# Row numbers of the first tiles at the sort's end, layer two's first index in layer one's tail, and register loads ahead of a wait

## The chip, the cores and the metric

The kernel runs on one core of a Trainium2 chip. The metric is the device time of one execution in microseconds. Engines are named as the profile names them: PE (TensorE), DVE (VectorE), ACT (ScalarE), POOL (GpSimd) and SP (SyncE, which here only issues transfers). Each engine's instructions stand as the code writes them, and engines meet at semaphores.

## The reference

Two graph attention layers over 12500 service nodes and 200000 edges plus one loop per node, then a dense layer over 2048 requests:

```python
def gat_conv(x, src, dst, W, att_src, att_dst, bias, heads):
    h = (x @ W).reshape(N, heads, Fout)
    a_s = einsum('nhc,hc->nh', h, att_src); a_d = einsum('nhc,hc->nh', h, att_dst)
    e = leaky_relu(a_s[src] + a_d[dst], 0.2)
    ex = exp(e - segment_max(e, dst)[dst])
    alpha = ex / (segment_sum(ex, dst)[dst] + 1e-16)
    return segment_sum(h[src] * alpha[:, :, None], dst).reshape(N, heads * Fout) + bias
g = elu(gat_conv(service_emb, src, dst, W1, att_src1, att_dst1, b1, heads=2))
g = gat_conv(g, src, dst, W2, att_src2, att_dst2, b2, heads=1)
x = concatenate([user_emb[user_idx], g[context_idx].reshape(2048, -1)], axis=1)   # 2048 x 256
return x @ fc_w + fc_b                                                            # 2048 x 12500
```

All is float32; the graph layers have 64 features a head.

## The kernel before

**The sort.** `weights_and_sort` packs each edge into one 32-bit key (target node, source row) and sorts 128 x 2048 keys with a network of compares on DVE; seven times the array is transposed on PE and back (L390). While it runs, the node table of layer one is made and stored. At the end DVE signals `sorted_keys`, SP writes the keys to memory (L252) and waits for them, and the block ends. A block's end is a barrier: every engine waits until the others are done.

**Layer one.** `sum_messages` works on tiles of 128 sorted edges, 64 tiles to a group, 26 groups. For each tile POOL fetches the 128 source rows of the table with one indirect transfer (L1379), whose row numbers stand in one column of `rows_now`, which holds two groups; the first tile of each group is fetched row by row by SP (L1411). For each group PE transposes the scores (L1435), DVE runs a prelude of some 30 small operations, scans along the sorted edges among them (L1528 to L1593), that makes the softmax exponents, ACT takes the exponentials (L1486, L1487), PE turns the weights (L1449), ACT copies them (L1495, `weights_copied`). Then for each of 64 tiles DVE makes a weighted one-hot matrix (L1620), PE multiplies it with the fetched rows (L1456), and DVE adds the product at the tile's first node in the accumulator `acc` (L1602). The first node of each tile, in `window`, is read into registers 32 at a time by `values_load_multi_w_load_instructions`. POOL may fetch group g + 2 once PE has summed group g (`summed`) and ACT has copied its row numbers (L1491, `rows_copied`). From the fourth group on, a chunk of 512 finished nodes is divided, passed through elu and multiplied with W2 amid each group (`node_updates`), and stored in the table of layer two.

**The index of layer one** (`index_tiles`, handed to `sum_messages` as `meanwhile`) reads the sorted keys back from memory transposed, so that a tile lies across the partitions, in two parts: the first 128 tiles alone (`parts = [(0, 1), ...]`), then twelve blocks of 128 tiles at once. DVE unpacks them (L630 to L650), PE transposes (L612 to L614), and of block 0 DVE writes `rows_now` (L657) and counts up `rows_copied`. `choose_granules` behind it picks those granules of 4 keys that layer two needs.

**The tail of layer one** (`tail_vector`, `tail_tensor`, `tail_scalar`, `tail_sync`): the last two chunks of nodes, one in the bank `ps_node`, one in `ps_sum[0]`: denominators on PE (L1084), `invert` on DVE (L1117, L1120), sums on PE, `divide` and `below` on DVE (L1126, L1132), `parts` on ACT, `elu` on DVE (L1139), the product with W2 on PE (L1106), copies on ACT, stores on SP (L1162).

**Layer two** adds 4 groups of 32 tiles of asked edges. Its first index (`index_asked` with b = 0) stands in a block of its own, `index_asked_first`: 16 operations on DVE (L718 to L740) on the keys that POOL gathered during layer one's last group, then three transposes on PE (L753 to L755), three copies on DVE (L744 to L746), and four transfers of marks by SP (L706). Then layer two's block begins: ACT copies the row numbers (L1477) and POOL fetches. `finish_nodes` and `dense_layer` follow, each a block.

## Time and profile before

| | us |
|---|---|
| median of 3 runs | 3446.54 (3445.03 to 3447.77) |
| the profiled execution | 3446.13, its span 3444.3 |
| busy in the span | PE 2001.0, weight loads 1183.2, DVE 2563.7, ACT 160.4, POOL 1866.8 |
| sort, POOL's first table fetch | 0 to 468.8 |
| layer one, from that fetch to the last add | 468.8 to 2631.3 |
| tail, layer two's first index | 2631.3 to 2660.7 |
| layer two's fetches, its last adds, last nodes | 2660.7 to 2870 |
| dense layer | 2870 to 3444 |

Busy time counts an instruction's own time on its engine. A timeline row gives the start and length in us from the span's beginning; what stands in brackets is how long the engine had been idle before it and which instruction released it. "issue" means that it waited for nothing that the profile shows. A wait row sums such idle times.

### The profile page before, as it was taken

To read this page: it belongs to the slowest core of one execution; us is meant where nothing else is said; L and a number is where in the kernel's file an instruction comes from. 1 tells how busy PE (TensorE), PEld (TensorE's weight loads), DVE (VectorE), ACT (ScalarE), POOL (GpSimd) and SP (SyncE) were. 2 spreads that over 40 slices of the span, in tenths; PEclk is the share of its full clock that TensorE was granted. 3 is DMA by queue.
4 is the path that set the end of the run, shared out by engine and by line. 5 is a ranking of instruction groups with operands and counts; after the bars stand their busy time and mean duration, and the time that the engine had idled before them with its cause. 6 is when DMAs were issued, how large, how long until landed. Compare 5 with 4: busy or idle time off the path is not lost. (4 is left out here: it accounts for less than half of the span.)

```text
span 3444.3 us, 45457 instructions
## 1 busy us (share of the span) xinstructions
PE 2001.0 (58%) x8007; PEld 1183.2 (34%) x8008; DVE 2563.7 (74%) x6024; ACT 160.4 (5%) x434; POOL 1866.8 (54%) x1934
## 2 busy tenths in 40 slices
PE   1221113665666655566666666555565246999999
PEld 1211101222232222223232322222233124888887
DVE  9999987777788877777887788777777355555554
ACT  0000002000000000000000000000000000100000
POOL 1410047777777777777777777777772753300000
PEclk6555555887888877778787788777787567999999
DMA  2100021111112111111111111111110116845544
GB/s 95 41 0 0 0 59 37 30 30 30 31 32 33 31 31 31 31 31 31 31 31 31 31 33 31 32 31 31 31 23 9 28 22 181 228 202 239 232 185 194
DMA packets 114074, 212.14 MB, mean 62 GB/s; under 512 B 67270, under 2 KB 70458, under 8 KB 101238
## 3 DMA queue, kind: packets, MB, share of 16 engines
q0 software_dynamic: 61184, 64.57, 12.7%
q1 hardware_dynamic: 38496, 123.94, 9.3%
q10 hardware_dynamic: 14096, 20.85, 1.8%
q14 instruction: 256, 2.10, 0.2%
q8 instruction: 42, 0.69, 0.1%
HBM read 94.66 MB, written 113.17 MB: 60 GB/s over the span
## 5 line engine op out<-in xcount | busy, mean ns | idle before, releaser
L1379 POOL DMA_INDIRECT layer_fetched<-table,layer_rows_now x1766 | 1707.9, 967 | 608.4 <-issue 535.4
L1456 PE MATMUL layer_ps_sum<-layer_onehot,layer_fetched 128*65 128x256 f32 (+1 forms) x3584 | 1171.0, 433 | 331.5 <-DVE layer_onehot L1620 265.6
L1620 DVE SCALAR_TENSOR_TENSOR layer_onehot<-layer_ps_weights,layer_places_now,layer_weights_now 128x256 f32<-128x256 f32 (+1 forms) x1792 | 821.4, 461 | 35.1 <-issue 34.0
L1456 PEld LDWEIGHTS layer_ps_sum<-layer_onehot,layer_fetched 128*65 128x65 f32 x3584 | 430.2, 152 | 950.6 <-DVE layer_onehot L1620 904.5
L1602 DVE TENSOR_TENSOR graph_acc<-graph_acc,layer_ps_sum 65x256 f32 (+1 forms) x1792 | 711.8, 397 | 48.6 <-PE layer_ps_sum L1456 30.3
L1851 DVE TENSOR_TENSOR dense_results<-dense_ps,dense_fc_b 128x500 f32<-128x500 f32 x400 | 271.3, 678 | 251.1 <-PE dense_ps L1906 251.1
L1906 PE MATMUL dense_ps<-dense_w_high,dense_x_low 128*128 128x500 f32 x800 | 312.4, 390 | 0.0
L1906 PE MATMUL dense_ps<-dense_w_high,dense_x_high 128*128 128x500 f32 x800 | 311.6, 390 | 0.0
L1906 PE MATMUL dense_ps<-dense_w_low,dense_x_high 128*128 128x500 f32 x800 | 311.5, 389 | 0.0
L1435 PE MATMUL layer_ps_scores<-all_ident,layer_fetched 128*64 128x128 f32 (+1 forms) x112 | 29.5, 413 | 314.4 <-DMA layer_fetched<-table,layer_rows_now 314.4
L1532 DVE TENSOR_TENSOR layer_own_loop<-layer_ps_scores,graph_marks 64x256 f32<-64x256 f32 (+1 forms) x30 | 11.9, 398 | 222.2 <-PE layer_ps_scores L1435 222.2
L1906 PEld LDWEIGHTS dense_ps<-dense_w_low,dense_x_high 128*128 128x128 f32 x800 | 150.9, 189 | 30.8
L1906 PEld LDWEIGHTS dense_ps<-dense_w_high,dense_x_high 128*128 128x128 f32 x800 | 150.8, 189 | 30.3
L1906 PEld LDWEIGHTS dense_ps<-dense_w_high,dense_x_low 128*128 128x128 f32 x800 | 150.7, 188 | 30.7 <-DVE dense_x_low L1838 0.2
L390 PE MATMUL sort_turned<-all_ident,sort_key_a 128*128 128x128 f32 x112 | 25.0, 416 | 222.5 <-DVE sort_key_a L532 222.5
L854 POOL IOTA layer_wanted<- 128x34 f32 x1 | 0.2, 178 | 267.9 <-POOLq L133 267.9
L1435 PEld LDWEIGHTS layer_ps_scores<-all_ident,layer_fetched 128*64 128x64 f32 (+1 forms) x112 | 14.8, 158 | 328.4 <-issue 326.5
L293 POOL DMA_INDIRECT all_ranks<-rank_of,sort_idx x48 | 54.3, 1131 | 126.8 <-DMA rank_of<-sort_rank 112.5
L1449 PE MATMUL layer_ps_weights<-all_ident,layer_z 64*128 64x64 f32 (+1 forms) x56 | 12.7, 321 | 167.5 <-ACT layer_z L1487 167.5
L1617 DVE TENSOR_TENSOR graph_acc<-graph_acc,layer_ps_small 65x2 f32 (+1 forms) x30 | 4.6, 154 | 129.7 <-issue 129.7
L390 PEld LDWEIGHTS sort_turned<-all_ident,sort_key_a 128*128 128x128 f32 x112 | 22.7, 225 | 224.7 <-DVE sort_key_a L532 224.7
L1120 DVE RECIPROCAL graph_nodes_now<-graph_nodes_now 128x512 f32<-128x512 f32 x24 | 80.5, 3353 | 0.8
(326 smaller groups left out, 1886.7 us busy)
## 6 DMA issues: line engine op xcount, KB each, us to landing
out<-dense_results SPq DMA_DIRECT2D x80, 1250.0 KB, 4.4
layer_fetched<-table SPq DMA_DIRECT2D x3328, 0.3 KB
layer_fetched<-table,layer_rows_now POOLq DMA_INDIRECT x1766, 2.5
dense_raw<-in_L_rec_fc_w ACTq DMA_DIRECT2D x4, 2500.0 KB, 12.8
dense_fc_b<-in_L_rec_fc_b ACTq DMA_DIRECT2D x5, 1250.0 KB, 13.1
table<-sort_table SPq DMA_DIRECT2D x1, 3369.1 KB
sort_nodes<-in_L_rec_service_emb SPq DMA_DIRECT2D x1, 3125.0 KB
...
```

Of the source, the lines that this page charges most:

```text
L293: nc.gpsimd.indirect_dma_start(keep["ranks"][:, c:c + 1], None, dram["rank_of"], bass.IndirectOffsetOnAxis(ap=idx[:, c:c + 1], axis=0)).th ...
L390: last = nc.tensor.transpose(out, inp, ident[:, :])
L1120: nc.vector.reciprocal(nodes[:, 0, 0:blocks * P], nodes[:, 0, 0:blocks * P]).then_inc(inverted, 1)
L1379: nc.gpsimd.indirect_dma_start(fetched[:, r, :], None, table, bass.IndirectOffsetOnAxis(ap=rows_now[:, r:r + 1], axis=0)).then_inc(landed[ ...
L1435: t = nc.tensor.transpose(ps_scores[:, c, :], fetched[:, tiles, LOADS + c], ident[:, :])
L1449: nc.tensor.transpose(turned_weights[:, h, :], weight[:, h, :], ident[0:rows, 0:rows])
L1456: nc.tensor.matmul(ps_sum[r % SLOTS][0:LOADS, 0:heads * P], fetched[:, half * rows + r, 0:LOADS], onehot[:, r % SLOTS].rearrange("p h c -> ...
L1532: mine.did(v.tensor_tensor(own_loop[:, :, :], ps_scores[:, heads:both, :], marks[:, 2, at_marks, :].to_broadcast([rows, heads, P]), ALU.add))
L1602: v.tensor_tensor(to, to, ps_sum[q % SLOTS][0:LOADS, 0:heads * P].rearrange("p (h c) -> p h c", h=heads), ALU.add).then_inc(added, 1)
L1620: v.scalar_tensor_tensor(out=onehot[:, r % SLOTS, :, :], in0=lane_close.unsqueeze(1).to_broadcast([P, heads, P]), scalar=places_now[:, r:r ...
L1851: v.tensor_tensor(results[:, t % ring, piece(s)], ps[s][:, 0:cols], fc_b[:, slot, piece(s)], ALU.add).then_inc(biased, 1)
L1906: q = nc.tensor.matmul(ps[s][:, 0:cols], a[:, k, own], b[:, slot, k, piece(s)], start=(n == 0), stop=(n == len(terms) - 1))
```

## The change

There are three edits.

1. In the sort's block, once the keys are sorted, PE transposes the first 8 partitions of `key_a`, 16 times 8 x 128, into one bank, and DVE unpacks the 128 x 128 keys there (into pieces of `key_b`) and writes `rows_now`, which now belongs to `keep` and outlives the block. `index_tiles` unpacks all thirteen blocks in one part and no longer writes `rows_now`; block 0's row transpose falls away. POOL counts `rows_copied` up itself.
2. `index_asked` is cut into `fields` (6 operations), `places` (10) and `copies` (3), and `sync` into `sync_marks` and `marks_landed`. For b = 0 they stand in layer one's tail: `fields` ahead of `invert`, `places` ahead of `divide`, `copies` behind `elu`; PE's three transposes behind the products, into `ps_sum[1]`; SP's marks ahead of the stores, and the wait for them behind. The block `index_asked_first` is gone. DVE waits for the gathered keys itself (`keys2_in`).
3. In the group loop DVE loads the first 32 registers of `window` ahead of the wait for `weights_copied`. The load at the 33rd tile stays.

```diff
@@ -390,6 +393,11 @@
                             last = nc.tensor.transpose(out, inp, ident[:, :])
                         last.then_inc(after_turn, 1)
 
+            pe.wait_ge(sorted_keys, 1)
+            for c in range(tiles_per):
+                last = nc.tensor.transpose(turned[:, c * first_parts:(c + 1) * first_parts],
+                                           key_a[0:first_parts, c * P:(c + 1) * P], ident[0:first_parts, 0:first_parts])
+            last.then_inc(first_turned, 1)
 
         @block.vector
         def _(dve):
@@ -555,12 +563,30 @@
             dve.sem_inc(sorted_keys, 1)
 
 
-def index_tiles(nc, dram, keep, m, scratch, ps_free, rows_now, rows_copied):
-
-
-
-
-    parts = [(0, 1), (1, BLOCKS)]
+            first_key, field, node, edge, loop, own = (key_b[:, n * P:(n + 1) * P] for n in range(6))
+            dve.wait_ge(first_turned, 1)
+            mine.then(v.tensor_copy(first_key.rearrange("e (p c) -> e c p", c=tiles_per),
+                                    turned[:, 0:P].rearrange("e (c p) -> e c p", p=first_parts)))
+            mine.did(v.tensor_scalar(field.bitcast(I32), first_key.bitcast(I32), 1, FIELD,
+                                     ALU.logical_shift_right, ALU.bitwise_and))
+            mine.did(v.tensor_scalar(node.bitcast(I32), first_key.bitcast(I32), NODE_AT, FIELD,
+                                     ALU.logical_shift_right, ALU.bitwise_and))
+            mine.settle()
+            mine.did(v.tensor_copy(edge, field.bitcast(I32)))
+            mine.did(v.tensor_copy(own, node.bitcast(I32)))
+            mine.settle()
+            mine.then(v.tensor_scalar(loop, edge, 0.0, None, ALU.is_equal))
+            mine.then(v.scalar_tensor_tensor(out=own, in0=own, scalar=1.0, in1=loop, op0=ALU.add, op1=ALU.mult))
+            mine.then(v.scalar_tensor_tensor(out=keep["rows_now"][:, :], in0=edge, scalar=-1.0, in1=own,
+                                             op0=ALU.add, op1=ALU.add))
+
+
+def index_tiles(nc, dram, keep, m, scratch, ps_free):
+
+
+
+
+    parts = [(0, BLOCKS)]
     at = [6 * COLS]
 
     def room(words):
...
@@ -609,7 +635,8 @@
                     pe.wait_ge(rows_out, b - 1)
                     pe.wait_ge(places_out, b - 1)
                 to = ps_free[b % 2]
-                nc.tensor.transpose(to[:, 0:P], row[:, b, :], keep["ident"][:, :])
+                if b:
+                    nc.tensor.transpose(to[:, 0:P], row[:, b, :], keep["ident"][:, :])
                 nc.tensor.transpose(to[0:1, P:2 * P], node[:, b, 1:2], keep["ident"][:, :])
                 nc.tensor.transpose(ps_free[2 + b % 2][:, 0:P], loop[:, b, :], keep["ident"][:, :]).then_inc(rows_turned, 1)
 
...
@@ -1186,16 +1227,20 @@
         for n, slot, blocks in both:
             for b in range(blocks):
                 rows_of(pe, n, b, slot, blocks)
-
-    def tail_vector(dve):
+        index["tensor"](pe, 0)
+
+    def tail_vector(dve, index):
+        index["fields"](dve, 0)
         for n, slot, blocks in both:
             invert(dve, n, slot, blocks)
         set_ones(dve, 1)
+        index["places"](dve, 0)
         for n, slot, blocks in both:
             divide(dve, n, slot, blocks)
             below(dve, n, slot, blocks)
         for n, slot, blocks in both:
             elu(dve, n, slot, blocks)
+        index["copies"](dve, 0)
 
     def tail_scalar(act):
         for n, slot, blocks in both:
@@ -1369,6 +1415,7 @@
         @block.gpsimd
         def _(pool):
             if meanwhile:
+                pool.sem_inc(rows_copied, 2)
                 meanwhile["gpsimd"](pool)
             def two_groups(i, chunks, last=False):
                 for half in range(2):
@@ -1412,7 +1459,9 @@
                                              ).then_inc(single_landed[half], 16)
 
                 each_run(sp, [(0, pairs)], two_groups)
+                index["sync_marks"](sp, 0)
                 update["tail"]["sync"](sp)
+                index["marks_landed"](sp, 0)
             if general:
                 for _ in in_general(sp, "sync"):
                     join(sp, 3)
@@ -1592,7 +1641,14 @@
 
                 mine.then(v.tensor_scalar(old[:, :], old[:, :], 0.0, None, ALU.min))
                 dve.sem_inc(exponents_ready, 1)
+                _, batch = nc.values_load_multi_w_load_instructions(
+                    keep["window"][0:1, bass.ds((group - skipped) * rows, REG_BATCH)],
+                    engines=[mybir.EngineType.DVE], min_val=0, max_val=acc.shape[2] - P,
+                    skip_runtime_bounds_check_because="nodes are below NODES")
+                at = dict(enumerate(batch))
                 dve.wait_ge(weights_copied, group + 1)
+                first_col = acc[:, :, bass.ds(at[0], 1)]
+                mine.then(v.tensor_tensor(first_col, first_col, ps_factor.unsqueeze(2), ALU.mult))
 
                 def add_run(q):
                     dve.wait_ge(summed, group * rows + (2 * rows + q + 1))
@@ -1602,20 +1658,14 @@
                     v.tensor_tensor(to, to, ps_sum[q % SLOTS][0:LOADS, 0:heads * P].rearrange(
                         "p (h c) -> p h c", h=heads), ALU.add).then_inc(added, 1)
 
-
-                at = {}
                 for r in range(rows + 2):
                     if r < rows:
-                        if r % REG_BATCH == 0:
+                        if r and r % REG_BATCH == 0:
                             _, batch = nc.values_load_multi_w_load_instructions(
                                 keep["window"][0:1, bass.ds((group - skipped) * rows + r, REG_BATCH)],
                                 engines=[mybir.EngineType.DVE], min_val=0, max_val=acc.shape[2] - P,
                                 skip_runtime_bounds_check_because="nodes are below NODES")
                             at |= {r + n: x for n, x in enumerate(batch)}
-                        if r == 0:
-                            first_col = acc[:, :, bass.ds(at[0], 1)]
-                            mine.then(v.tensor_tensor(first_col, first_col, ps_factor.unsqueeze(2), ALU.mult))
-                    if r < rows:
 
                         v.scalar_tensor_tensor(
                             out=onehot[:, r % SLOTS, :, :], in0=lane_close.unsqueeze(1).to_broadcast([P, heads, P]),
@@ -1630,7 +1680,8 @@
 
             each_run(dve, group_runs, one_group)
             if update:
-                update["tail"]["vector"](dve)
+                meanwhile["keys2_in"](dve)
+                update["tail"]["vector"](dve, index)
             if general:
                 dve.wait_ge(added, always * rows + SLOTS)
                 for _ in in_general(dve, "vector"):
...
@@ -2013,7 +2062,9 @@
                 "r (x g e) -> r x g e", x=3, g=GROUPS2)
             index = index_asked(nc, dram, keep, Mem(nc, graph, "index2"), room[:, few_marks:].bitcast(F32),
                                 lambda b: all_marks2 if b else marks2)
-            index_asked_first(nc, index)
+            sum_messages(nc, dram["table1"], keep, keep["marks"], acc, HEADS1, "layer1", ROWS, GROUPS,
+                         meanwhile=meanwhile, update=update, index=index, dram_singles=dram["singles"])
+            m = Mem(nc, graph, "graph2")
             acc2 = m.sbuf("acc", [LOADS, HEADS2, WIDTH2])[:, :, :]
             sum_messages(nc, dram["table2"], keep, marks2, acc2, HEADS2, "layer2", ROWS2, P // ROWS2,
                          general={"update": update["again"], "index": index, "marks": all_marks2})
```

DVE at the sort's end. Before, its last compare, the barrier, the first unpacking of block 0, and the copy to `rows_now` (here `layer_rows_now`):

```order
L460 TENSOR_TENSOR sort_key_a<-sort_key_b 128x1024 [waits sort_step]
L461 TENSOR_TENSOR sort_key_a<-sort_key_b 128x1024
L133 UNCONDITIONAL_BRANCH [waits sort_step]
L1508 UNCONDITIONAL_BRANCH [waits barrier_Pool_Activation_PE_DVE_SP_release]
L630 TENSOR_SCALAR graph_acc<-graph_acc 128x128 [waits layer1_keys_in0]
L632 TENSOR_SCALAR graph_acc<-graph_acc 128x130 [waits layer1_index_step]
...
L657 CAST layer_rows_now<-layer_ps_sum 128x128 [waits layer1_index_step,layer1_rows_turned]
L660 CAST graph_window<-layer_ps_sum 1x128
L630 TENSOR_SCALAR graph_acc<-graph_acc 128x1536 [waits layer1_keys_in1]
```

Now (`graph_rows_now` is the same tile in `keep`):

```order
L469 TENSOR_TENSOR sort_key_a<-sort_key_b 128x1024
L568 COPY sort_key_b<-sort_turned 128x16x8 [waits sort_step,sort_first_turned]
L570 TENSOR_SCALAR sort_key_b<-sort_key_b 128x128 [waits sort_step]
L572 TENSOR_SCALAR sort_key_b<-sort_key_b 128x128
L575 CAST sort_key_b<-sort_key_b 128x128 [waits sort_step]
L576 CAST sort_key_b<-sort_key_b 128x128
L578 TENSOR_SCALAR sort_key_b<-sort_key_b 128x128 [waits sort_step]
L579 SCALAR_TENSOR_TENSOR sort_key_b<-sort_key_b 128x128 [waits sort_step]
L580 SCALAR_TENSOR_TENSOR graph_rows_now<-sort_key_b 128x128 [waits sort_step]
L133 UNCONDITIONAL_BRANCH [waits sort_step]
L1557 UNCONDITIONAL_BRANCH [waits barrier_Pool_Activation_PE_DVE_SP_release]
L657 TENSOR_SCALAR graph_acc<-graph_acc 128x1664 [waits layer1_keys_in0]
```

The row numbers are now written before the barrier, from `key_b`'s pieces; behind it the unpacking is 1664 wide, thirteen blocks of 128, at once.

DVE in a group of layer one, from the prelude's end to the first one-hot. TENSOR_LOAD is the load of 32 registers, L1617 or L1651 the first use of one. Before:

```order
L1590 TENSOR_TENSOR layer_old<-layer_old,layer_top 1x2
L119 REGISTER_ALU
L1593 TENSOR_SCALAR layer_old<-layer_old 1x2 [waits layer1_step]
L119 REGISTER_ALU
L1610 ISA [waits layer1_step,layer1_weights_copied]
L1610 TENSOR_LOAD graph_window
L1617 ISA
L1617 TENSOR_TENSOR graph_acc<-graph_acc,layer_ps_small 65x2
L119 REGISTER_ALU
L1620 SCALAR_TENSOR_TENSOR layer_onehot<-layer_ps_weights,layer_places_now,layer_weights_now 128x256 [waits layer1_step]
```

Now:

```order
L1639 TENSOR_TENSOR layer_old<-layer_old,layer_top 1x2
L119 REGISTER_ALU
L1642 TENSOR_SCALAR layer_old<-layer_old 1x2 [waits layer1_step]
L119 REGISTER_ALU
L1644 ISA [waits layer1_step]
L1644 TENSOR_LOAD graph_window
L1651 ISA [waits layer1_weights_copied]
L1651 TENSOR_TENSOR graph_acc<-graph_acc,layer_ps_small 65x2
L119 REGISTER_ALU
L1670 SCALAR_TENSOR_TENSOR layer_onehot<-layer_ps_weights,layer_places_now,layer_weights_now 128x256 [waits layer1_step]
```

The load stood behind the wait for `weights_copied` and now stands ahead of it.

DVE in the tail of layer one and behind it. Before, inversion, ones, first division, last elu, barrier, index:

```order
L1117 TENSOR_SCALAR graph_nodes_now<-graph_ps_node 128x512 [waits update_den_ready]
L1120 RECIPROCAL graph_nodes_now<-graph_nodes_now 128x512 [waits update_eps_added]
...
L1112 MEMSET layer_fetched 128x268
L1126 TENSOR_TENSOR graph_nodes_now<-graph_ps_node,graph_nodes_now 128x512 [waits update_sums_ready,update_inverted]
...
L1139 SCALAR_TENSOR_TENSOR layer_fetched<-layer_fetched 128x256 [waits update_parts_ready]
L1268 UNCONDITIONAL_BRANCH
L767 UNCONDITIONAL_BRANCH [waits barrier_Pool_Activation_PE_DVE_SP_release]
L718 TENSOR_SCALAR graph_marks<-graph_keys 128x136
L719 TENSOR_SCALAR graph_marks<-graph_keys 128x128
L721 CAST graph_marks<-graph_marks 128x136 [waits index2_step]
...
L740 TENSOR_SCALAR graph_marks<-graph_marks 128x128 [waits index2_step]
L744 CAST graph_rows<-graph_ps_node 128x128 [waits index2_step,index2_turned_all]
```

Now (L758 to L764 are `fields`, L770 to L784 `places`, L792 to L794 `copies`):

```order
L758 TENSOR_SCALAR graph_marks<-graph_keys 128x136 [waits layer1_chosen_in]
...
L764 CAST graph_marks<-graph_marks 128x128
L1158 TENSOR_SCALAR graph_nodes_now<-graph_ps_node 128x512 [waits update_den_ready,index2_step]
L1161 RECIPROCAL graph_nodes_now<-graph_nodes_now 128x512 [waits update_eps_added]
...
L1153 MEMSET layer_fetched 128x268
L770 CAST graph_marks<-graph_marks 128x128
...
L784 TENSOR_SCALAR graph_marks<-graph_marks 128x128 [waits index2_step]
L1167 TENSOR_TENSOR graph_nodes_now<-graph_ps_node,graph_nodes_now 128x512 [waits index2_step,update_sums_ready,update_inverted]
...
L1180 SCALAR_TENSOR_TENSOR layer_fetched<-layer_fetched 128x256 [waits update_parts_ready]
L792 CAST graph_rows<-layer_ps_sum 128x128 [waits index2_turned_all]
...
L1313 UNCONDITIONAL_BRANCH [waits index2_step]
L1557 UNCONDITIONAL_BRANCH [waits barrier_Pool_Activation_PE_DVE_SP_release]
```

The index stands in three pieces between the steps of the last nodes, and behind the barrier layer two begins at once.

## Rows read from the trace of the kernel before

**Rows 1.** Waits of POOL: engine line waited for: us in total, times, longest us.

```profile
POOL layer_fetched L1379 <- issue: 535.4, 1756, 0.3
...
POOL layer_fetched L1379 <- PE layer_ps_sum L1456: 2.4, 8, 0.3
```

**Rows 2.** Window 1000 to 2553: busy (x instructions) by engine, clock, DMA.

```profile
1000.00:2553.00 1553.00, 955.88 (x3595) 459.88 (x3594) 1228.46 (x3327) 53.54 (x174) 1175.55 (x1239) 0.79 0.19 31
```

**Rows 3.** Timeline, sort's end: start us, us, engine line op tiles [idle before].

```profile
455.12 1.22 DVE L461 TENSOR_TENSOR sort_key_a<-sort_key_b 128x1024 f32<-128x1024 f32 x1
...
461.27 0.18 POOL L854 IOTA layer_wanted<- 128x34 f32 x1 [267.92 <-POOLq L133]
...
463.12 0.23 DVE L630 TENSOR_SCALAR graph_acc<-graph_acc 128x128 int32<-128x128 int32 x1 [6.78 <-DMA graph_acc<-keys]
...
467.62 0.29 DVE L657 CAST layer_rows_now<-layer_ps_sum 128x128 int32<-128x128 f32 x1 [1.13 <-PE layer_ps_sum L614]
...
468.78 1.31 POOL L1379 DMA_INDIRECT layer_fetched<-table,layer_rows_now  x1 [7.34 <-DVE layer_rows_now L657]
```

**Rows 4.** Waits of SP's queue at the sort's end.

```profile
SPq L133 <- DMA keys<-sort_key_a: 3.7, 1, 3.7
```

**Rows 5.** Timeline: PE's last sixteen transposes of the sort.

```profile
427.31 3.67 PE L390 MATMUL sort_turned<-all_ident,sort_key_b 128*128 128x128 f32 x16 [14.03 <-DVE sort_key_b L461]
```

**Rows 6.** DMAs issued 460 to 470: line engine kind, KB each, us to landing.

```profile
graph_acc<-keys SPq DMA_DIRECT2D x1, 780.0 KB, 4.9
```

**Rows 7.** Timeline of POOL, fetches beside VectorE work; the VectorE scan.

```profile
485.39 0.95 POOL L1379 DMA_INDIRECT layer_fetched<-table,layer_rows_now  x1 [0.30 <-issue]
...
501.16 4.42 DVE L915 TENSOR_TENSOR_SCAN graph_acc<-graph_acc 128x2048 f32<-128x2048 f32 x1 [0.15 <-DVE graph_acc L910]
501.43 4.91 POOL L1379 DMA_INDIRECT layer_fetched<-table,layer_rows_now  x1 [0.30 <-issue]
```

**Rows 8.** Timeline: end of group 0's adds, POOL's 127th fetch.

```profile
646.11 1.50 DVE L1602 TENSOR_TENSOR graph_acc<-graph_acc,layer_ps_sum 65x256 f32 x3
...
659.10 0.95 POOL L1379 DMA_INDIRECT layer_fetched<-table,layer_rows_now  x1 [0.30 <-issue]
```

**Rows 9.** Timeline: last group of layer one, before its first add.

```profile
2558.18 1.04 PE L1435 MATMUL layer_ps_scores<-all_ident,layer_fetched 128*64 128x128 f32 x4 [9.40 <-DMA layer_fetched<-table,layer_rows_now]
...
2571.22 0.27 ACT L1495 COPY layer_weights_now<-layer_ps_weights 128x128 f32<-128x128 f32 x1 [0.80 <-PE layer_ps_small L1451]
...
2573.85 0.15 DVE L1617 TENSOR_TENSOR graph_acc<-graph_acc,layer_ps_small 65x2 f32 x1 [4.44 <-issue]
```

**Rows 10.** Timeline: the same place in layer two's last group.

```profile
2833.41 0.15 DVE L1617 TENSOR_TENSOR graph_acc<-graph_acc,layer_ps_small 65x1 f32 x1 [3.68 <-issue]
```

**Rows 11.** Timeline: layer one's tail, the index, layer two's start.

```profile
2629.78 1.50 DVE L1602 TENSOR_TENSOR graph_acc<-graph_acc,layer_ps_sum 65x256 f32 x3
...
2641.45 0.69 DVE L1126 TENSOR_TENSOR graph_nodes_now<-graph_ps_node,graph_nodes_now 128x512 f32<-128x512 f32 x1 [1.60 <-PE graph_ps_node L1084]
...
2647.93 0.41 SPq L1162 DMA_DIRECT2D table<-layer_fetched  x1
2652.01 0.23 DVE L718 TENSOR_SCALAR graph_marks<-graph_keys 128x136 int32<-128x136 int32 x1 [6.73 <-PEq L1268]
...
2654.93 0.23 DVE L740 TENSOR_SCALAR graph_marks<-graph_marks 128x128 f32<-128x128 f32 x1
...
2656.62 0.27 DVE L746 CAST graph_window<-graph_ps_node 1x128 int32<-1x128 f32 x1
2659.60 0.24 ACT L1477 COPY layer_rows_now<-graph_rows 128x64 int32<-128x64 int32 x1 [11.69 <-PEq L762]
...
2660.70 0.94 POOL L1379 DMA_INDIRECT layer_fetched<-table,layer_rows_now  x1 [63.25 <-ACT layer_rows_now L1477]
```

**Rows 12.** Waits of DVE, 600 to 2500.

```profile
DVE layer_own_loop L1532 <- PE layer_ps_scores L1435: 139.3, 24, 13.8
...
DVE layer_first L1528 <- issue: 60.8, 23, 2.9
```

84 lines of the change are left out of this document (48 added, 36 removed).

## The prediction

> **What bounds the kernel now.** I read the waits of POOL first. Of 1766 table fetches, 1756 start 0.3 us after the one before with nothing to wait for; PE's sums held up eight, by 0.3 us at most [rows 1]. Then the window over the middle of layer one: 1239 fetches in 1553 us are 1.253 us each, while VectorE is busy 1228 of the 1553 [rows 2]. A fetch is 0.94 us of POOL and 0.30 us between two. So layer one's length is the number of POOL's fetches, 26 x 63 = 1638, by 1.25 us, and VectorE, with the largest busy share, has spare time: in 24 groups it waits 139.3 us for the scores, 5.8 us a group [rows 12]. Layer two is the same with 128 fetches. What is to be gained lies where POOL stands still or where its last fetch has landed: ahead of POOL's first fetch at 468.78 [rows 3], behind the last landing of each layer [rows 9, 10], and from layer one's last add at 2631.28 to POOL's next fetch at 2660.70 [rows 11]. The dense stage behind is PE's and isn't touched. The profiled execution took 3446.13 us, its span 3444.3 and 1.8 around it; the median shown is 3446.54. The sum is made against 3446.13 and then moved by the 0.4 between them.
>
> **Part one, POOL's first fetch.** Before, VectorE's last compare ends at 456.34 (455.12 + 1.22), the block ends when the keys have landed in memory (SP waits 3.7 us for that), POOL's first instruction of the new block is at 461.27, and its first fetch only at 468.78, since the keys come back from memory, are unpacked and are transposed first [rows 3, 4]. The change makes the numbers of the first 128 tiles in the old block: 16 transposes on PE and 8 operations on VectorE. The trace has no transpose of 8 partitions; the nearest row is 16 transposes of 128 x 128 at the end of the same sort, 3.67 us [rows 5]. The new ones stream 8 columns where those stream 128 but load as many weights each, so I take 3.3 us, with 3.67 as the upper bound and, as the lower, so little that all of it ends below SP's wait. The 16 operations of the layer-two index, mostly of the same 128 x 128, go from 2652.01 to 2655.16, 0.2 us each [rows 11]; here 8, mostly each waiting for the one before: 2.1 us (1.6 to 2.4). 456.34 + 0.1 + 3.3 + 0.1 + 2.1 = 461.9. SP's wait ended near 460.8, and POOL's first instruction came 0.45 us behind it, so the block now ends about 1.1 us later, and POOL's first instruction is at 462.4. From a semaphore to the fetch behind it POOL needs 0.87 us (467.91 to 468.78 [rows 3]; 2659.84 to 2660.70 [rows 11]); with its small iota of 0.18 the first fetch is at 463.5, 5.3 us earlier.
>
> What stands behind the block's end moves too. The keys' two reads become one of 845 KB. The larger of the two, 780 KB, landed after 4.9 us [rows 6]; I take 5.3 for the whole, so VectorE begins its index at 467.8 and not in part at 463.12. Its twelve wide blocks become thirteen: some 17 us, the stretch in which POOL's nine slow fetches stand (468.78 to 485.39 [rows 3, 7]), become 18.5. The start of layer one's real work on VectorE is then about 1.5 us later than before. That is covered: group 0 waited for POOL's 63rd fetch anyway, and its adds ended at 647.61 where POOL's 127th fetch, the first that needs them, stood at 659.10 [rows 8]. 11.5 us of cover, of which the earlier POOL takes about 5 and the later VectorE 1.5. If it were gone, each further us would be lost one for one.
>
> One cost grows. Beside wide VectorE work POOL's fetches stretch: nine fetches from 468.78 to 485.39 take 16.6 us where 9 x 1.25 = 11.2 were due, and one beside a scan of 4.42 us takes 4.91 [rows 3, 7]. A thirteenth block adds a twelfth of that 5.4: 0.45 us. The first four fetches now fall before VectorE's wide work begins, but while the keys are read. If the stretch is VectorE's doing, these four take 1.25 each; if it is the key reads', they take 1.65 as the first does (1.31 + 0.30), and 1.6 us more go. The fetch beside the scan has no such read near it, so I count them at 1.25. Part one: 5.3 - 0.45 = 4.8 us, bounds 2.5 to 6.0.
>
> The Trainium skill ("SBUF — State Buffer", section on the shared port pair) says that a POOL-issued DMA is held because VectorE keeps a pair of memory ports that the descriptor writer needs, and that DMA traffic never slows an engine. By that page the four cost 1.25 each and the sum stays; by the reading that it denies, part one is 3.2 us. The page infers that operations with two inputs in SBUF do not hold descriptors up; the row of 4.91 us beside the scan says that here they do.
>
> **Part two, registers ahead of the wait.** In layer one's last group the first add comes 4.44 us after VectorE's prelude; the weights that it waits for are copied at 2571.49, and 2.36 us later, the time of loading 32 registers, it starts [rows 9]. With the loads first, they run beneath the wait of 4.44 - 2.36 = 2.1, and the add comes 2.36 after the prelude: 2.1 us earlier, 2.0 with a little for the semaphore. In layer two's last group the gap is 3.68 [rows 10], so 3.68 - 2.36 = 1.3 us. In all the other 28 groups the next scores wait for POOL, and the gain is nothing. Bounds: 0, should the add wait for the loads' results at its own place in any case, and 2.1 + 2.3, all of both loads. Part two: 3.3 us. Nothing queues behind the moved loads but VectorE's own rows; ACT and PE have their semaphore before them.
>
> **Part three, layer two's first index in the tail.** Before: last add ends 2631.28, the last store is issued at 2647.93, VectorE's index begins at 2652.01 when the store has landed and the block is over, ends its first 16 operations at 2655.16, PE transposes, VectorE copies, SP moves the marks, another block ends, ACT copies the rows at 2659.60 and POOL begins at 2660.70 [rows 11]. After: the six unpacking operations (1.0 us of the 3.15) run while PE makes the denominators, a wait of over 2 us. The other ten (2.1 us) stand ahead of the first division, which before had waited 1.60 us for PE [rows 11]; 0.5 us come through and move both stores. The transposes and three copies follow the last product, and end near 2650 on the old clock, 2 us before the last store has landed; the four marks' transfers are queued on SP ahead of the stores but issued at about 2642 to 2645, when SP has nothing else until 2647. So ACT's copy follows the block's end at the distance it had, 0.4 us: 2651.5 + 0.5 + 0.45 = 2652.45 instead of 2659.60. Part three: 7.1 us. Bounds: 7.7 if nothing shows; 2.8 if the index's whole 4.9 us (2652.01 to 2656.9) came onto the path and only the second block's end and the marks went.
>
> **Sum.** 4.8 + 3.3 + 7.1 = 15.2 us. 3446.13 - 15.2 = 3430.9, and on the median's scale 3431.3 us.
>
> **The rivals.**
> A, the head start isn't kept: PE or VectorE at the sort's end is so slow, or group 2's fetch so soon, that POOL gains nothing over layer one. For it: no row shows the small transposes. Against: it would take 4.8 us more at the sort's end, or more than the 5 us of cover that are left. Time 3431.3 + 4.8 = 3436.1.
> B, the index lands on the tail's path, 4.3 us of it: 3435.6. For it: VectorE's queue is in order, and a late index operation holds the divisions. Against: the 2 us and 1.6 us gaps.
> C, the register loads do what they did, being waited for at the add: 3434.6.
> D, two of A, B and C together: 3439 to 3441, within the bound.
> E, slower: VectorE takes POOL's place as layer one's bound. The place is the group loop, whose code is laid out anew. VectorE has 5.8 us spare in each of 24 groups [rows 12]. A gap at the loop's start already costs up to 2.9 us a group [rows 12]; two more such gaps would only use up the spare time, three cost 24 x (8.7 - 5.8) = 70 us: 3501. It decides from 5.8 + 15.2/24 = 6.4 us more per group. Against: nothing is added to the loop, and the change takes 2 us out of it.
>
> **How the numbers follow.** Forecast 0.66, A 0.10, B 0.08, C 0.06, D 0.07, E 0.03. This kernel's measurement tells about 0.2%, 6.9 us, from no change. The forecast and A to C are faster by more than that (3439.6 is the edge): 0.90; D is mostly within: 0.07; E slower: 0.03. The range: all gains at their upper bounds are 6.0 + 4.4 + 7.7 = 18.1, which gives 3428.4, and with the scatter of a median 3427; the upper end takes in A to C, 3438.
>
> **What would show it.** POOL's first fetch within a us of 463.5 and its spacing 1.25 from 600 on; in each group, the gap ahead of the first add 2.4 us instead of 4.4 and 3.7; from layer one's last add to POOL's next fetch about 22.3 us instead of 29.4; the POOL waits still without PE; the first division of the tail some 0.5 us later against the last add. Wrong would be: POOL waiting for sums at group 2, a span of layer one shorter or longer than 1638 fetches at 1.25 with the early stretch, or a dense stage that differs by over a us.

## The result and the profile after

The changed kernel takes 3432.21 us (median of five, 3430.71 to 3435.07), beside 3447.77 for the kernel before on the same chip (3445.03 to 3449.98). The ratio is 0.9958, with a 95% interval of 0.9946 to 0.9970: faster by 0.42%, and 15.6 us by the medians. The forecast was 3431.3, from 3427 to 3438.

The profiled execution took 3432.21 us with a span of 3430.4; before it was 3446.13 and 3444.3. The span is 13.9 us shorter. A few marks in the two traces show where:

| mark (us from the span's start) | before | after | earlier by |
|---|---|---|---|
| POOL's first fetch | 468.78 | 462.36 | 6.4 |
| POOL's 1638th fetch, layer one's last | 2553.76 | 2547.84 | 5.9 |
| layer one's last add ends | 2631.28 | 2622.73 | 8.6 |
| POOL's next fetch, layer two's first | 2660.70 | 2644.79 | 15.9 |
| layer two's last fetch | 2819.51 | 2803.66 | 15.9 |
| PE's first `finish` transpose | 2853.53 | 2836.54 | 17.0 |
| end of the span | 3444.3 | 3430.4 | 13.9 |

**The sort's end.** The timeline of the changed kernel, to be read beside [rows 3 to 5] (start, us, engine, line, operation, and in brackets the idle time before it with what ended it):

```profile
455.20 1.22 DVE L469 TENSOR_TENSOR sort_key_a<-sort_key_b 128x1024 f32<-128x1024 f32 x1
...
456.54 1.88 PE L398 MATMUL sort_turned<-all_ident,sort_key_a 8*128 8x8 f32 x16 [25.46 <-DVEq L563]
458.45 0.37 DVE L568 COPY sort_key_b<-sort_turned 128x128 f32<-128x128 f32 x1 [2.03 <-PE sort_turned L398]
...
460.24 0.29 DVE L580 SCALAR_TENSOR_TENSOR graph_rows_now<-sort_key_b 128x128 int32<-128x128 f32 x1
461.26 0.40 SPq L617 DMA_DIRECT2D graph_acc<-keys  x1
461.36 0.18 POOL L892 IOTA layer_wanted<- 128x34 f32 x1 [267.97 <-POOLq L133]
...
462.36 0.96 POOL L1426 DMA_INDIRECT layer_fetched<-table,graph_rows_now  x1 [0.82 <-issue]
463.62 0.94 POOL L1426 DMA_INDIRECT layer_fetched<-table,graph_rows_now  x1 [0.31 <-issue]
...
466.34 1.89 DVE L657 TENSOR_SCALAR graph_acc<-graph_acc 128x1664 int32<-128x1664 int32 x1 [5.81 <-DMA graph_acc<-keys]
467.36 0.95 POOL L1426 DMA_INDIRECT layer_fetched<-table,graph_rows_now  x1 [0.30 <-issue]
468.26 1.04 DVE L659 TENSOR_SCALAR graph_acc<-graph_acc 128x1690 int32<-128x1690 int32 x1
468.61 1.88 POOL L1426 DMA_INDIRECT layer_fetched<-table,graph_rows_now  x1 [0.30 <-issue]
```

The sixteen transposes took 1.88 us, and VectorE wrote the last row number at 460.53. The block ended when it did before, since SP still waited 3.7 us for the keys' store, as in [rows 4]: POOL's iota stands at 461.36 (461.27 in [rows 3]). The first four fetches, which begin while the keys are read back (461.26 to 466.34), take 0.94 to 0.96 us. So does the fifth (0.95), though it begins amid VectorE's first wide unpacking (L657, 1664 elements in 1.89 us). The sixth, which begins 0.35 us into the next step (L659, 1690 elements in only 1.04 us), takes 1.88. So wide work on VectorE does not stretch a fetch as such; which steps do comes below.

**POOL's waits**, beside [rows 1] (us in total, times, longest):

```profile
POOL layer_fetched L1426 <- issue: 499.7, 1637, 0.8
...
POOL layer_fetched L1426 <- PE layer_ps_sum L1505: 0.3, 1, 0.3
```

In this stretch (460 to 2600) POOL stands still for PE once, for 0.3 us.

**The groups' first add, and the tail.** One timeline, in order of time: the first add of layer one's last group (beside [rows 9]), the tail (beside [rows 11]), and the first add of layer two's last group (beside [rows 10]):

```profile
2566.01 0.15 DVE L1651 TENSOR_TENSOR graph_acc<-graph_acc,layer_ps_small 65x2 f32 x1 [2.49 <-ACT layer_weights_now L1544]
...
2621.23 1.50 DVE L1658 TENSOR_TENSOR graph_acc<-graph_acc,layer_ps_sum 65x256 f32 x3
2622.66 0.22 DVE L758 TENSOR_SCALAR graph_marks<-graph_keys 128x136 int32<-128x136 int32 x1
...
2624.95 0.69 DVE L1158 TENSOR_SCALAR graph_nodes_now<-graph_ps_node 128x512 f32<-128x512 f32 x1 [1.27 <-PE graph_ps_node L1125]
...
2633.08 0.23 DVE L784 TENSOR_SCALAR graph_marks<-graph_marks 128x128 f32<-128x128 f32 x1
2633.53 0.69 DVE L1167 TENSOR_TENSOR graph_nodes_now<-graph_ps_node,graph_nodes_now 128x512 f32<-128x512 f32 x1 [0.23 <-DVE graph_marks L784]
...
2640.02 0.41 SPq L1203 DMA_DIRECT2D table<-layer_fetched  x1
...
2643.71 0.24 ACT L1526 COPY graph_rows_now<-graph_rows 128x64 int32<-128x64 int32 x1 [3.71 <-PEq L1313]
2644.79 0.94 POOL L1426 DMA_INDIRECT layer_fetched<-table,graph_rows_now  x1 [53.26 <-ACT graph_rows_now L1526]
...
2816.37 0.15 DVE L1651 TENSOR_TENSOR graph_acc<-graph_acc,layer_ps_small 65x1 f32 x1 [2.48 <-issue]
```

The gaps of 4.44 and 3.68 us ahead of the first add are now 2.49 and 2.48. From the last add (its end, 2622.73) to POOL's next fetch pass 22.1 us instead of 29.4.

**The dense stage.** From PE's first `finish` transpose to the end of the span it is 593.9 us, where before it was 590.8. The loss stands at its start. Timeline of the changed kernel:

```profile
2867.35 0.69 PE L1936 MATMUL dense_turned<-all_ident,dense_gathered 128*128 128x128 f32 x2 [19.49 <-DMA dense_gathered<-nodes,all_ranks]
...
2868.28 1.17 POOL L1925 DMA_INDIRECT dense_gathered<-nodes,all_ranks  x1 [0.30 <-issue]
2868.66 0.38 ACTq L1841 DMA_DIRECT2D dense_raw<-in_L_rec_fc_w  x1
...
2876.58 0.69 PE L1936 MATMUL dense_turned<-all_ident,dense_gathered 128*128 128x128 f32 x2 [8.54 <-DMA dense_gathered<-nodes,all_ranks]
```

PE turns the second tile group of `x` 9.2 us after the first; before it was 4.1 (2884.30 and 2888.41). Here ACT's load of the next 2.5 MB of weights is issued 0.4 us behind the start of the last gather that the second turn needs (2868.28). Before, it was 2.7 us behind it; the same four rows of the kernel before:

```profile
2884.30 0.69 PE L1885 MATMUL dense_turned<-all_ident,dense_gathered 128*128 128x128 f32 x2 [19.43 <-DMA dense_gathered<-nodes,all_ranks]
2884.37 1.16 POOL L1874 DMA_INDIRECT dense_gathered<-nodes,all_ranks  x1 [0.30 <-issue]
...
2887.10 0.38 ACTq L1790 DMA_DIRECT2D dense_raw<-in_L_rec_fc_w  x1
...
2888.41 0.69 PE L1885 MATMUL dense_turned<-all_ident,dense_gathered 128*128 128x128 f32 x2 [3.42 <-DMA dense_gathered<-nodes,all_ranks]
```

This was not in the forecast, and some runs below go after it.

### The profile page after: what moved, and what is told of

Read it like the earlier page. It is cut to its first block and busy times, and to the rows that moved or that the text cites. A ratio compares the mean times of both kernels' runs of the same rounds, so it can differ in the third digit from the quotient of the medians.

```text
span 3430.4 us, 45468 instructions
## 1 busy us (share of the span) xinstructions
PE 2004.9 (58%) x8022; PEld 1190.8 (35%) x8023; DVE 2566.5 (75%) x6016; ACT 160.3 (5%) x434; POOL 1867.1 (54%) x1934
## 5 line engine op out<-in xcount | busy, mean ns | idle before, releaser
L1426 POOL DMA_INDIRECT layer_fetched<-table,graph_rows_now x1766 | 1708.4, 967 | 591.9 <-issue 538.0
L1489 PE MATMUL layer_ps_small<-all_ident,layer_tails 64*4 64x64 f32 (+3 forms) x120 | 16.6, 288 | 95.7 <-DVEq L1601 95.7
## 6 DMA issues: line engine op xcount, KB each, us to landing
dense_fc_b<-in_L_rec_fc_b ACTq DMA_DIRECT2D x5, 1250.0 KB, 13.9
```

Source lines behind the costliest of these rows:

```text
L1426: nc.gpsimd.indirect_dma_start(fetched[:, r, :], None, table, bass.IndirectOffsetOnAxis(ap=rows_now[:, r:r + 1], axis=0)).then_inc(landed[ ...
L1489: t = nc.tensor.transpose(to, tails[:, c:c + n], ident[0:rows, 0:rows])
```

## The experiments

Ratios are to the kernel before, run beside it on the same chip, with their 95% interval. Its own median there was 3447.77 us beside after, 3452.43 beside the three parts alone and late_load, 3448.29 beside after_again, before_small, regs_small and after_small, and 3452.37 beside the other four; it was profiled once, in an execution of 3446.13 us, so the stretches of the runs are compared with that one profile, mostly from another chip. "Long fetches" are POOL's table fetches between 600 and 2547 us that took over 1.05 us; their "excess" is what they took over 0.94. Stretch is the time from POOL's first to its 1638th fetch.

| run | median us | ratio | stretch us | long fetches, excess us |
|---|---|---|---|---|
| before (profile) | 3447.77 | 1 | 2085.0 | 22, 7.4 |
| after | 3432.21 | 0.9958 [0.9946, 0.9970] | 2085.5 | 24, 7.9 |
| after_again | 3435.72 | 0.9960 [0.9946, 0.9973] | 2088.5 | 25, 9.0 |
| start_only | 3451.55 | 0.9998 [0.9989, 1.0007] | 2090.1 | 27, 8.3 |
| regs_only | 3456.90 | 1.0014 [1.0005, 1.0023] | 2094.5 | 34, 13.8 |
| tail_only | 3445.44 | 0.9981 [0.9972, 0.9990] | 2085.3 | 19, 7.3 |
| late_load | 3439.49 | 0.9961 [0.9948, 0.9975] | 2089.1 | 22, 8.4 |
| before_small | 3440.06 | 0.9974 [0.9965, 0.9983] | 2078.2 | 3, 0.5 |
| regs_small | 3436.69 | 0.9966 [0.9952, 0.9979] | 2076.8 | 2, 0.3 |
| start_small | 3437.07 | 0.9954 [0.9941, 0.9968] | 2077.7 | 4, 0.7 |
| after_small | 3426.48 | 0.9932 [0.9919, 0.9946] | 2078.8 | 4, 0.6 |
| after_psum | 3429.02 | 0.9933 [0.9919, 0.9946] | 2080.9 | 2, 0.3 |
| psum_users | 3428.82 | 0.9930 [0.9917, 0.9944] | 2082.1 | 3, 0.4 |
| pad_long | 3455.95 | 1.0007 [0.9998, 1.0016] | 2108.9 | 30, 11.0 |

### Each part alone

**start_only** has edit 1 of the change and nothing else; **regs_only** has edit 3; **tail_only** has edit 2.

> Only the sort's-end part (row numbers of the first 128 tiles) on the kernel before. Theory: POOL's first fetch at 462.4 as with the whole change, its last of layer one 6.0 us earlier than before, and the kernel 6 us faster, give or take what the dense stage's start does. Rival (the head start is eaten by slower fetches beside VectorE's wider index): the last fetch of layer one less than 3 us earlier.

> Only the register loads ahead of the wait. Theory: the idle time before the first add goes from 4.4 to 2.5 us in layer one and from 3.7 to 2.5 in layer two in every group, but only the last group of each layer counts: 3.4 us faster in all. POOL's last fetch of layer one stays at 2553.8. Rival (every group counts): 2 us x 26 = 50 us faster. Other rival: nothing.

> Only layer two's first index in layer one's tail. Theory: from layer one's last add to POOL's next fetch 22.1 us instead of 29.4, so 7.3 us faster. Rival (the index is on the tail's path): 3 us faster.

By the medians the three bring 0.9, -4.5 and 7.0 us, 3.4 together, where the whole brings 15.6. Only tail_only did as expected: 0.9981, 6.6 us, and from the last add to the next fetch 22.5 us. start_only made no difference, and regs_only was 0.14% slower, with all eleven runs above the slowest of before (3454.94 against 3453.85). Yet at their own places both do what they should: start_only's first fetch comes 1.00 us behind POOL's iota (7.51 in [rows 3]), and regs_only has 75.1 us from the last fetch to the last add where before had 77.5. What is longer is the stretch, by 5.1 and 9.5 us against the one profile of before. A first split of it: in regs_only 34 long fetches hold 13.8 us, in before 22 hold 7.4. The windows 600 to 2540 show it (length; POOL's busy us and, in brackets, its instructions; then clock, DMA share, GB/s). Before, then regs_only:

```profile
600.00:2540.00 1940.00, 1468.01 (x1548) 0.79 0.19 31
```

```profile
600.00:2540.00 1940.00, 1470.31 (x1541) 0.79 0.20 31
```

Seven fetches fewer in the same time. A long one of regs_only in the timeline, with its neighbour:

```profile
2056.48 1.32 POOL L1379 DMA_INDIRECT layer_fetched<-table,layer_rows_now  x1 [0.30 <-issue]
2056.50 0.48 DVE L1132 TENSOR_SCALAR graph_nodes_now<-graph_nodes_now,all_b 128x512 f32<-128x512 f32 x1
...
2058.10 0.95 POOL L1379 DMA_INDIRECT layer_fetched<-table,layer_rows_now  x1 [0.30 <-issue]
```

and one of before:

```profile
1341.38 1.70 POOL L1379 DMA_INDIRECT layer_fetched<-table,layer_rows_now  x1 [0.30 <-issue]
...
1341.59 0.68 DVE L1139 SCALAR_TENSOR_TENSOR graph_nodes_now<-graph_nodes_now 128x512 f32<-128x512 f32 x1
```

In both, the fetch had hardly begun when VectorE began a 128x512 step of the division, and both fetches end 0.8 us after that step does (2057.80 after 2056.98, and 1343.08 after 1342.27). So there is a theory of collisions, by which both steps hold up a fetch: each turn of the group loop puts these steps somewhere against POOL's 1.25 us rhythm, and an edit that shifts VectorE by a fraction of a us changes how many of them hit the start of a fetch.

### The two steps taken small

**before_small**, **regs_small**, **start_small** and **after_small** are before, the register part alone, part one alone and the whole change, each with those two steps shrunk (and the exponential reading the quotient, so the division's values are others):

```diff
-        nc.vector.tensor_scalar(nodes[:, 1, 0:blocks * P], nodes[:, 0, 0:blocks * P], keep["b1"][:, 0:1], 0.0,
+        nc.vector.tensor_scalar(nodes[:, 1, 0:8], nodes[:, 0, 0:8], keep["b1"][:, 0:1], 0.0,
...
-        nc.vector.scalar_tensor_tensor(out=nodes[:, 2, 0:blocks * P], in0=nodes[:, 1, 0:blocks * P], scalar=-1.0,
-                                       in1=nodes[:, 2, 0:blocks * P], op0=ALU.add, op1=ALU.add).then_inc(g_ready, 1)
+        nc.vector.scalar_tensor_tensor(out=nodes[:, 2, 0:8], in0=nodes[:, 1, 0:8], scalar=-1.0,
+                                       in1=nodes[:, 2, 0:8], op0=ALU.add, op1=ALU.add).then_inc(g_ready, 1)
```

> The kernel before, with two of the division's VectorE steps of layer one (the minimum, L1132, and the ELU's sum, L1139) shrunk from 128x512 to 128x8; the exponential reads the quotient instead, so the division's values are not the right ones. Theory of collisions: a fetch of POOL that starts up to 0.4 us before one of those two steps is 0.35 to 0.77 us longer (in before 22 fetches over 1.05 us hold 7.4 us in excess of 0.94, and 14 of them stand beside these steps with 6.9 us); without the steps the stretch from the first to the last fetch of layer one is 6 to 8 us shorter than before's 2085.0 and nearly no fetch behind 600 us is over 1.05 us; time 6 to 9 us less. Rival, that the fetches' length is set by their own landing places or by other transfers: the long fetches stay, time within 2 us.

> The register loads ahead of the wait alone, and the two 128x512 steps of the division shrunk as in before_small. Beside the kernel before, the same loads alone were 4.9 us slower (1.0014), though the last fetch to the last add had become 2.4 us shorter. Theory of collisions: the loads shift VectorE's steps against POOL's fetches, so more of the large steps fall on a fetch's start (34 fetches over 1.05 us with 13.8 us of excess, against 22 with 7.4); without the large steps the loads bring what they should: 2 to 3.5 us less than before_small. Rival, that the loads cost something of their own in every group (a later fetch, a later add): regs_small is 4 to 6 us slower than before_small.

> Part one alone (row numbers of the first 128 tiles at the sort's end), with the two 128x512 steps of the division shrunk as in before_small. With these steps whole, part one alone had made no difference (0.9998), though the first fetch should go out some 6 us earlier. Theory of collisions: without them the head start comes through, and the kernel is 5 to 6.5 us less than before_small, that is 13 to 15 us less than before (0.9958), with a stretch from first to last fetch as long as before_small's 2078.2. Rival, head start not kept (group 0's late scores or the sort's end give it back): before_small's time, 0.9974 of before.

> The whole change with the two steps shrunk as in before_small. Theory of collisions: against before_small it is 13 to 17 us less, much as after against before (after's collisions, 24 fetches over 1.05 us with 7.9 us, were as many as before's). Rival, that the change's gain in layer one hangs on the collisions: under 11 or over 19 us less.

The time of before_small, regs_small and after_small is what the theory of collisions said, and start_small is a little beyond it (6.9 us where 5 to 6.5 were expected). before_small is 8.2 us under before (3440.06 and 3448.29 on one chip), its stretch 6.8 us shorter than in before's profile, and 3 long fetches are left. regs_small is 3.4 us under before_small by the medians; the two intervals overlap, but the traces show the gain at its two places: last fetch to last add 74.25 us against 77.00, and layer two's last fetch to `finish` 33.25 against 34.42. start_small is at 0.9954 against before_small's 0.9974, some 6.9 us (on two chips, so with a few us of doubt). after_small is 13.6 us under before_small. The window of regs_small, 13 fetches more than in regs_only:

```profile
600.00:2540.00 1940.00, 1466.46 (x1554) 0.79 0.20 31
```

### What in a step holds a fetch

**after_psum** is the whole change and computes the same values, with the division written so that VectorE has neither of the two steps in its old form. ScalarE makes the minimum, and the ELU's sum keeps its size and its 0.68 us but reads the exponential from PSUM:

```diff
-        nc.vector.tensor_scalar(nodes[:, 1, 0:blocks * P], nodes[:, 0, 0:blocks * P], keep["b1"][:, 0:1], 0.0,
-                                ALU.add, ALU.min).then_inc(below_ready, 1)
...
-        nc.vector.scalar_tensor_tensor(out=nodes[:, 2, 0:blocks * P], in0=nodes[:, 1, 0:blocks * P], scalar=-1.0,
+        nc.vector.scalar_tensor_tensor(out=nodes[:, 2, 0:blocks * P], in0=rooms[slot][0][:, 0:blocks * P], scalar=-1.0,
...
+        nc.scalar.activation(nodes[:, 1, 0:blocks * P], nodes[:, 0, 0:blocks * P], ACT.Relu, bias=keep["nb1"][:, 0:1],
+                             scale=-1.0).then_inc(below_ready, 1)
...
-        nc.scalar.activation(nodes[:, 1, 0:blocks * P], nodes[:, 1, 0:blocks * P], ACT.Exp).then_inc(parts_ready, 1)
+        nc.scalar.activation(bank[:, 0:blocks * P], nodes[:, 1, 0:blocks * P], ACT.Exp, scale=-1.0).then_inc(parts_ready, 1)
```

> The changed kernel, whole, with the division written so that VectorE has no step of 128x512 left whose operands all lie in SBUF: ScalarE makes the negated minimum from the quotient (one activation more), writes the exponential into the division's PSUM bank, and the ELU's sum on VectorE reads it there. Theory, that what lengthens a fetch is a long VectorE step with all operands in SBUF: nearly no fetch of layer one behind 600 us is over 1.05 us, and the time is 6 to 9 us under the changed kernel's (ratio to before about 0.9935). Rival, that a long step lengthens a fetch wherever its operands lie: only the minimum's half of the gain, 3 to 5 us. Rival, that ScalarE's longer turn delays the division or layer one's tail: not faster than the changed kernel.

0.9933 where about 0.9935 was expected, some 9 us under the changed kernel (by the ratios, as the two ran on different chips), so both rivals fall: the minimum alone would have brought 3 to 5 us. The timeline of after_psum at a moment where the sum begins 0.29 us after a fetch's start; in its old form it lengthened every fetch in which it began 0.18 to 0.21 or 0.41 us after the start:

```profile
1571.50 0.95 POOL L1428 DMA_INDIRECT layer_fetched<-table,graph_rows_now  x1 [0.31 <-issue]
1571.79 0.68 DVE L1179 SCALAR_TENSOR_TENSOR graph_nodes_now<-graph_ps_node,graph_nodes_now 128x512 f32<-128x512 f32 x1
1572.75 0.95 POOL L1428 DMA_INDIRECT layer_fetched<-table,graph_rows_now  x1 [0.30 <-issue]
```

Five of its 22 such steps began within 0.38 us of a fetch's start, and none of those fetches is over 0.95 us; eight began over 0.85 us after a start, and the next fetch is not over 0.95 either. The theory as I had put it (any long step with all operands in SBUF) is nevertheless too wide. In the eight traces whose kernels have these steps whole (before, after, after_again, the three parts alone, late_load, pad_long) I sorted all steps on 128x512 by how long after a fetch's start they began. Of 66 minima (L1132, 0.48 us) that began within 0.38 us, 63 lengthened that fetch, by 0.35 to 0.72 us. All 11 ELU sums (L1139) did, by 0.74 to 0.77, and all 42 that began over 0.85 us after a fetch's start lengthened the next one, by up to 0.36. Of the steps that read the PSUM bank (L1117, L1126; 111 of them) none did by more than 0.01, and none of 76 reciprocals (L1120) did, although they run 3.35 us in SBUF alone. So neither length nor SBUF by itself decides. The two of this size that hold a fetch are the `tensor_scalar` that runs at 0.48 us where the one that reads PSUM takes 0.68, and the sum of two SBUF operands.

They do it differently, though. 21 minima that began 0.37 to 0.55 us after a fetch's start still lengthened it, until 0.12 us after their own end, while of 121 sums that began 0.42 to 0.85 us after, none lengthened the fetch under way. And they are not alone: the short scans of a group's prelude on the marks in SBUF hold a fetch that begins while they run, by up to 0.2 us. Beside them stand 8 of before's 22 long fetches, with 1.1 of the 7.4 us, so the two steps' share of it is 6.2 and not 6.9 as before_small's expectation has it:

```profile
1129.94 0.39 DVE L1529 TENSOR_TENSOR_SCAN layer_last<-graph_marks 64x128 f32 x1
1129.97 1.11 POOL L1379 DMA_INDIRECT layer_fetched<-table,layer_rows_now  x1 [0.30 <-issue]
```

The Trainium skill ("SBUF — State Buffer", section "Who interferes with whom" and the box on DMAs issued by POOL) tells of a VectorE operation in a two-port mode that keeps POOL from writing descriptors until it ends. The minimum fits it, and so does the fixed distance of 0.8 us between a step's end and the fetch's. The Trainium skill's page counts an operation with two SBUF inputs only against a POOL instruction that itself reads SBUF, and infers that it does not keep descriptors from being written. The 11 of 11 sums show that here it holds a fetch. A fetch takes its row numbers from a tile in SBUF, so it may be such an instruction, and that only its first 0.41 us are open to the sums would fit; but no run parts the reading of the row numbers from the writing of descriptors, so this stays open.

### Group 0's cover

**pad_long** is the changed kernel with 70 fills on VectorE ahead of the first group:

```diff
+            if meanwhile:
+                for n in range(70):
+                    v.memset(top[:, :, :], 0.0).then_inc(padded, 1)
+                    dve.wait_ge(padded, n + 1)
```

> The changed kernel with 70 fills of a small tile, about 21 us, on VectorE ahead of layer one's first group. The forecast took group 0's cover from the trace of before as 11.5 us (POOL's 127th fetch has that long after group 0's last add), and after shows 10.9 left. Theory: POOL waits for the rooms that group 0 frees, 10 us in all: layer one's last add and the time come 8 to 12 us later. Rival, that VectorE has no cover that counts, since it gives back each later add: 19 to 21 us. Rival, that the waiting is made up since VectorE is idle between groups: under 3 us.

The ratio went from 0.9958 and 0.9960 to 1.0007, some 16 us, more than expected. The size of the pad was off (26.7 us of fills for some 21), not the cover; the fills, and POOL's waits from 600 to 2600:

```profile
577.74 26.72 DVE L1566 MEMSET layer_top<- 64x256 f32 x70 [0.22 <-DVE graph_asked_groups L1058]
```

```profile
POOL layer_fetched L1428 <- issue: 472.3, 1548, 0.3
POOL layer_fetched L1428 <- PE layer_ps_sum L1507: 18.3, 6, 16.8
```

Group 0's last add ends at 669.21 instead of 641.57 in the changed kernel, 27.6 us later; POOL's 127th fetch, which stood 10.9 us behind it there (652.42), waits 16.8. 27.6 - 10.9 = 16.7.

### The dense stage's start

**after_again** is the changed kernel on another chip. **late_load** issues the weights' second load, with its bias, two turns of `x` later. **psum_users** is after_psum with the user indices read in the sort's block and clamped ahead of layer two.

```diff
-            load_span(1)
-            load_bias(1, 1)
             for t in range(tiles):
+                if t == 2:
+                    load_span(1)
+                    load_bias(1, 1)
```

> The whole change, and in the dense stage the second weight load (2.5 MB) and its bias are issued by ACT two tiles of x later. In the profile of the changed kernel PE's second turn of x came 9.2 us behind the first (4.1 before), waiting for gathers that landed behind that load, and of 17.0 us that the graph stages had gained 13.9 were left at the end. Theory (the load overtakes the gathers): the distance is 5 us or less again and the kernel 17 to 18 us faster than before. Rival (the gathers are late for another reason, the first weight pieces or their own number): distance still 8 to 9 us, 14 to 15.5 us faster.

> The changed kernel once more, to have it beside the three that follow and the kernel before. Both theories: the ratio to before is again near 0.9958 (13 to 15 us less), and in the profile the first product of the second pair of tile groups in the dense stage (second turn of x) again stands about 9 us behind the first turn, where before has 4. If the distance is 4 here, the late gathers are scatter of one run and not the change's.

> after_psum, and the dense stage's user indices read in the sort's block and clamped ahead of layer two, so that POOL's gathers start when the stage does. Theory, that the 4.2 or 9 us between the first two turns of x is a race between POOL's gathers and the load of the next 2.5 MB of weights, which ScalarE issues when the first are cast: with the gathers 3 to 5 us earlier they win it, the distance is near 4 or less, and the time is 2 to 4 us under after_psum. Rival, that the weights' own landing bounds the stage's start: the distance falls, the time stays within 1 us.

after_again repeats the ratio (0.9960) but not the distance: 4.3 us. Its timeline:

```profile
2871.82 0.94 POOL L1925 DMA_INDIRECT dense_gathered<-nodes,all_ranks  x1 [0.30 <-issue]
2871.84 0.69 PE L1936 MATMUL dense_turned<-all_ident,dense_gathered 128*128 128x128 f32 x2 [19.26 <-DMA dense_gathered<-nodes,all_ranks]
...
2875.17 0.39 ACTq L1841 DMA_DIRECT2D dense_raw<-in_L_rec_fc_w  x1
...
2876.13 0.69 PE L1936 MATMUL dense_turned<-all_ident,dense_gathered 128*128 128x128 f32 x2 [3.60 <-DMA dense_gathered<-nodes,all_ranks]
```

The load went out 3.4 us behind the start of the last gather that the second turn needs, and the second turn was on time. start_only, which changes nothing in this stage, had 9.5. So it looks like a race between POOL's gathers and ACT's load. In the four profiles where the load goes out 0.3 to 0.5 us behind that gather (after, start_only, after_small, pad_long) the distance is 8.8 to 9.9 us, and in the other ten, at 2.2 us or more, it is 3.2 to 5.6. All four have part one, and the five kernels without it never lost; but the changed kernel did both, so it is not settled whether part one has a share in it.

Nor did winning it bring anything that could be measured. late_load has a distance of 4.0, but its ratio (0.9961) is the changed kernel's, some 4 us short of what its theory said. It is no clean test, as it also holds the weights back: it has the longest dense stage of all (596.0 us). psum_users, whose first turn comes 2.7 us earlier, has a distance of 5.5 where after_psum has 4.8, and is within 0.2 us of it: the theory missed, and of the rival only the time came out. That the weights' landing bounds the stage's start would fit, but is not shown. Over the fourteen profiles the time from `finish` to the end runs from 590.8 to 596.0 us, with either distance; before's is the lowest. The difference lies in the first 100 us: PE is busy 73.2 of them in before, 69.1 in the changed kernel and 69.7 in late_load, and idle 5.7 to 5.8 us in all the rest of the stage in each.

## Why the prediction came out

The forecast of 3431.3 stands 0.9 us from the median of 3432.2, and all its rivals fell. But that is closer than its steps were: at `finish` the kernel was 17.0 us ahead where the sum has 15.2, and the dense stage, which was to give nothing back, gave back 3.1. Two misses nearly cancel. There is luck in a third thing that the forecast never weighed: the changed kernel has as many collisions as before (24 long fetches with 7.9 us, 22 with 7.4), where regs_only, one part of it, has 34 with 13.8.

**Part one: 4.8 us forecast, 6.4 at the first fetch and 5.9 at the last.** The first fetch was to come at 463.5 and came at 462.36, just outside the us that it was given. The step that was mis-sized is the sixteen small transposes: 3.3 us, taken near the row of 128 x 128 [rows 5], and 1.88 measured. With it the block was to end 1.1 us later, and all of it lay beneath SP's wait, so the lower bound was the right value. The first fetches beside the keys' read take 0.94 to 0.96 us, so the stretch is VectorE's doing and not the read's, as the forecast had it, though not that of wide work as such (the fifth fetch, amid 1.89 us of it, took 0.95). The forecast's other reading was priced a little high: its own row gives 1.61 us a fetch (1.31 + 0.30) where it took 1.65, which makes 1.4 us for four and not 1.6. The twelfth of stretch that the thirteenth wide block was to add, 0.45 us, is not to be seen: up to 600 us POOL is 32.75 us behind a rhythm of 1.248 us a fetch, and was 33.08. Cover of group 0: 10.9 us left where the forecast had 5, since it had let the earlier POOL use up cover that the earlier scores give back (they start when its 63rd fetch lands, and moved with it); pad_long measured it.

**Part two: 3.3 us (2.0 and 1.3) forecast.** In the trace 2.6 and 1.1: last fetch to last add 74.9 instead of 77.5, layer two's last fetch to `finish` 32.9 instead of 34.0. The place is right, and the sum of the two is 3.7 where 3.3 was forecast. What was not forecast is that the same edit shifts VectorE in every other group. "In all the other 28 groups the gain is nothing" was true of the waits, not of the collisions: alone, the edit lost 4.5 us, and without the two steps it won 3.4.

**Part three: 7.1 us forecast, 7.4 in the trace** (29.42 to 22.06), and 6.6 by tail_only's ratio. The first division came 0.6 us later against the last add (10.17 to 10.80), as 0.5 was forecast.

**The dense stage** was to differ by no more than a us and differed by 3.1. This step failed: the forecast's own list of what would show it wrong has a dense stage that differs by over a us. The change does not touch the stage's code, but the stage takes 590.8 to 596.0 us from profile to profile, whatever the kernel, and before's is the lowest of the fourteen; a bound of one us, from one profile, was too narrow.

**The rivals.** A (head start not kept): POOL's last fetch of layer one is 5.9 us earlier, and start_small keeps the head start alone. B: the tail's 22.06 excludes it. C: 2.49 and 2.48 ahead of the first add exclude it. D falls with A, B and C. E: POOL waits 0.3 us for PE in layer one.

**What stays open.** Collisions don't explain why start_only alone made no difference. Its profile is 4.5 us longer than before's. Its first fetch goes out 4.2 us earlier (its sort ended 2.2 us later than the changed kernel's), its stretch is 5.1 us longer, and at `finish` it is 0.3 us behind; the other 4.2 us are the dense stage's (595.0 against 590.8). Its excess of 8.3 us is near before's 7.4, but its other fetches are a little longer: those not over 1.05 us take 0.9469 us in the mean, and 0.9442 in before, which over 1548 fetches makes some 4 of the 5.1 us. regs_only, late_load, after_psum, psum_users and pad_long show a like level (0.9459 to 0.9467), after_again 0.9448, the others before's, on the same chips. What sets it no run shows. The kernel before was profiled on one chip only, and its median beside start_only is 4.7 us above that beside the changed kernel, so I can't say which of the two levels its runs had. If they had the longer one, this level explains nothing of the 6 us that start_only lacks. In regs_only the collisions hold 6.4 of the 9.5 us, and this level the other 3; besides, its first fetch came 2.4 us later than before's, with the same code up to there.
